# Attention tokenizer and routed experts: feats sums from a second load of the image, query chain beside pooling, eight matmuls without a reader

### What is the reference?

```python
def _L0_tok_ref(features, ...):
    x = features.reshape(b, c, h, s, w, s)
    reduce_feats = x.mean((3, 5)).reshape(b, c, hw).transpose(0, 2, 1)
    unf = x.transpose(0, 1, 2, 4, 3, 5).reshape(b, c, hw, n).transpose(0, 2, 3, 1)
    q = _ln(reduce_feats, ln_q_w, ln_q_b) @ Wq.T
    kv = _ln(unf, ln_kv_w, ln_kv_b) @ Wkv.T
    ...
    attn = jax.nn.softmax(jnp.einsum('bhpd,bhpnd->bhpn', q * scale, k), axis=-1)
    aggre = jnp.einsum('bhpn,bhpnd->bhpd', attn, v)
    ...
    return reduce_feats + aggre @ proj_w.T + proj_b
# then, with h the tokens (32 x 256 tokens of 256 channels):
h = _layernorm(h + attention(h))          # 8 heads, sigmoid gate on the output
h = _layernorm(h + experts(h))            # router, top 2 of 6, three layers each
```

### Which lines change?

- Eight pieces of an image (one chunk of 128 channels by one quarter of the pixels, 128x1024 values) are loaded a second time, into a buffer `XF` of two places, and VectorE sums the feats from there, two images ahead instead of one. Each place is refilled when its sum is done. The load of X no longer waits for the sums.
- The chain of the next image's query (turn of the feats, layer norm, turn, q, the stacking) moves to earlier places in the tail on all engines: the turn of the feats stands before the attention output, the turn of the normed query before the fourth pooling step, q before the final attention product, the first stacking before the seventh pooling step, the second before `project`. `router` and `logits` now stand together behind `project`.
- After each half of the attention output TensorE makes four 128x256 matmuls into bank 5 that nothing reads (`occupy`).
- The last two images get passes of their own (`after=False`, `more=False`), and images 0 and 1 sum the feats between the pixel statistics.

```diff
@@ -191,6 +191,7 @@
             c_eps, quarter_c = sb(one, "eps_times_c", GPQ), sb(one, "quarter_of_c", GPQ)
+            XF = sb(one, "feats_pixels", 2, PIX // QUARTERS)
             R = sb(one, "feats", CH, LOC)
...
@@ -274,6 +275,7 @@
             SPLITS = (6, 10, 13)
+            FEATS = QUARTERS * CH
             G_DVE = (5, 7)
...
@@ -285,9 +287,14 @@
                     wait(sp, s_made, at(t, QUARTERS, q + 1 - QUARTERS))
-                    wait(sp, feats_summed, at(t, QUARTERS, q + 1 - QUARTERS))
                     sp.dma_start(X[:, :, q * QP:(q + 1) * QP],
                                  x_img[t, :, :, q * QP:(q + 1) * QP]).then_inc(x_loaded[q], 16)
+
+                def load_feats(t, ahead, steps):
+
+                    for k in steps:
+                        wait(sp, feats_summed, at(t, FEATS, ahead * FEATS + k - 1))
+                        sp.dma_start(XF[:, k % 2, :], x_img[ahead:][t, :, k % CH, k // CH * QP:(k // CH + 1) * QP]).then_inc(feats_loaded[k % 2], 16)
                 def fill(b, parity):
...
@@ -328,13 +335,20 @@
                             load_raw(i + RAW_SLOTS)
+                load_feats(0, 1, range(0, 2))
                 move_splits(range(0, SPLITS[0]))
+                load_feats(0, 1, range(2, 4))
                 load_quarter(1, 0)
+                load_feats(0, 1, range(4, 6))
                 move_splits(range(SPLITS[0], SPLITS[1]))
+                load_feats(0, 1, range(6, 8))
                 load_quarter(1, 1)
                 move_splits(range(SPLITS[1], SPLITS[2]))
+                load_feats(0, 2, range(0, 2))
                 load_quarter(1, 2)
                 load_quarter(1, 3)
+                load_feats(0, 2, range(2, FEATS))
+                load_feats(0, 3, range(0, 2))
                 move_splits(range(SPLITS[2], 3 * E6))
...
@@ -342,17 +356,24 @@
                 fill(1, 1)
-                for q in range(QUARTERS):
-                    load_quarter(2, q)
+
+                def load_image(t):
+                    for q in range(QUARTERS):
+                        load_quarter(t, q)
+                    if not isinstance(t, int) or t + 1 < NB: load_feats(t, 1, range(2, FEATS))
+                    if not isinstance(t, int) or t + 2 < NB: load_feats(t, 2, range(0, 2))
+
+                load_image(2)
                 fill(2, 0)
-                for q in range(QUARTERS):
-                    load_quarter(3, q)
+                load_image(3)
                 fill(3, 1)
-                with sp.Fori(2, NB // 2) as j:
+                with sp.Fori(2, NB // 2 - 1) as j:
                     for k in range(2):
-                        for q in range(QUARTERS):
-                            load_quarter(2 * j + k, q)
+                        load_image(2 * j + k)
                         fill(2 * j + k, k)
+                for t in range(NB - 2, NB):
+                    load_image(t)
+                    fill(t, t % 2)
                 for b in range(NB, FILLS):
...
@@ -397,8 +418,8 @@
                 def turn_feats(t):
-                    wait(pe, feats_summed, at(t, QUARTERS, QUARTERS))
-                    wait(pe, s_taken, at(t, QUARTERS, 0))
+                    wait(pe, feats_summed, at(t, FEATS, FEATS))
+                    wait(pe, s_taken, at(t, QUARTERS, -1))
                     for l in range(LH):
...
@@ -406,6 +427,7 @@
                     wait(pe, qn_ready, at(t, 1, 1))
+                    wait(pe, s_taken, at(t, QUARTERS, 0))
                     for c in range(CH):
...
@@ -609,6 +631,10 @@
                     last.then_inc(ao_made, 1)
+                def occupy(n):
+                    for i in range(n):
+                        mm(halved(5)[:, i % 2, :], ident[:, :], NT[:, i % 2, :], start=True, stop=True)
+
                 def turn_h1(r):
...
@@ -662,32 +688,34 @@
                     if T: score_pair(t, PAIRS - 1)
+                    if T and more: turn_feats(t + 1)
                     if B:
                         attn_out(a, 0)
+                        occupy(4)
                         attn_out(a, 1)
+                        occupy(4)
                     if T:
                         pool_pixels(t, range(0, 2))
                         turn_scores(t, 1, r)
-                        pool_pixels(t, range(2, 4))
+                        pool_pixels(t, range(2, 3))
+                        if more: turn_qn(t + 1)
+                        pool_pixels(t, range(3, 4))
                         turn_probs(t, 1)
+                        if more: make_q(t + 1)
                     if B: attn_final(a)
                     if T:
-                        if more: turn_feats(t + 1)
                         pool_pixels(t, range(4, 6))
-                        if more: turn_qn(t + 1)
-                        pool_pixels(t, range(6, 7))
-                        if more: make_q(t + 1)
-                        pool_pixels(t, range(7, 8))
+                        if more: stack_q(t + 1, range(0, 2))
+                        pool_pixels(t, range(6, 8))
                     if B: turn_h1(a)
                     if T:
                         aggregate(t, 0)
                         aggregate(t, 1)
-                    if B: router(a)
-                    if T:
-                        if more: stack_q(t + 1, range(0, 2))
+                        if more: stack_q(t + 1, range(2, 4))
                         project(t)
-                    if B: logits(a)
-                    if T and more: stack_q(t + 1, range(2, 4))
+                    if B:
+                        router(a)
+                        logits(a)
                 turn_feats(0)
...
@@ -860,22 +889,23 @@
                     if T:
+                        if more: take_r(t + 1)
                         take_zs(t, range(0, 2))
                         exp_scores(t, 1)
-                        take_zs(t, range(2, 4))
-                        if more: take_r(t + 1)
+                        take_zs(t, range(2, 3))
+                        if more: take_qn(t + 1)
+                        take_zs(t, range(3, 4))
+                        if more: take_q(t + 1)
                         take_zs(t, range(4, 6))
-                        if more: take_qn(t + 1)
-                        take_zs(t, range(6, 7))
-                        if more: take_q(t + 1)
-                        take_zs(t, range(7, 8))
+                        if more: take_qs(t + 1, 0)
+                        take_zs(t, range(6, 8))
                     if B: take_h1(a)
-                    if T: take_agg(t)
-                    if B: take_router(a)
-                    if T and more:
-                        take_qs(t + 1, 0)
-                        take_qs(t + 1, 2)
-                    if B: exp_route(a, 0)
+                    if T:
+                        take_agg(t)
+                        if more: take_qs(t + 1, 2)
+                    if B:
+                        take_router(a)
+                        exp_route(a, 0)
                 take_r(0)
...
@@ -901,18 +932,19 @@
                 dve.memset(quarter_c[:, :], C / 4.0).then_inc(su_v, 1)
-                def sum_feats(t, q, c):
-
-                    wait(dve, x_loaded[q], at(t, 16, 16))
-                    wait(dve, r_turned, at(t, 1, 0))
-                    ins = dve.tensor_reduce(R[:, c, q * LPQ:(q + 1) * LPQ], X[:, c, q * QP:(q + 1) * QP].rearrange(
-                        "p (l n) -> p l n", n=N2), AX.X, ALU.add)
-                    if c == CH - 1:
-                        ins.then_inc(feats_summed, 1)
+                def sum_feats(t, steps):
+
+                    for k in steps:
+                        wait(dve, feats_loaded[k % 2], at(t - 1, 16 * QUARTERS, 16 * (k // CH + 1)))
+                        wait(dve, r_turned, at(t, 1, 0))
+                        dve.tensor_reduce(R[:, k % CH, k // CH * LPQ:(k // CH + 1) * LPQ], XF[:, k % 2, :].rearrange(
+                            "p (l n) -> p l n", n=N2), AX.X, ALU.add).then_inc(feats_summed, 1)
                 for q in range(QUARTERS):
+                    dve.wait_ge(x_loaded[q], 16)
                     for c in range(CH):
-                        sum_feats(0, q, c)
+                        dve.tensor_reduce(R[:, c, q * LPQ:(q + 1) * LPQ], X[:, c, q * QP:(q + 1) * QP].rearrange(
+                            "p (l n) -> p l n", n=N2), AX.X, ALU.add).then_inc(feats_summed, 1)
                 dve.wait_ge(setup_loads, SETUP_LOADS)
...
@@ -1188,6 +1220,7 @@
                             if p == 14: take_probs(t, 0)
+                            if not B and p < FEATS: sum_feats(t + 1, range(p, p + 1))
                         if B:
...
@@ -1196,39 +1229,32 @@
                         take_scores(t, QUARTERS - 1)
-                        if more: sum_feats(t + 1, 0, 0)
+                        if more: stats_r(t + 1)
                         scale_scores(t, 1)
                     if B:
                         gate_out(a, 0)
                         gate_out(a, 1)
                     if T:
```

(57 more changed lines are left out.)

### Where does the old version spend its time?

How to read it: one execution, slowest core, us unless ns; L and a number is a source line. 1 busy time by engine, 2 the same in 40 slices (tenths; PEclk the granted TensorE clock), 3 DMA queues, 4 the chain that set the end, 5 groups by cost and what they waited for, 6 DMA issues and landing times. The chain is left out here.

```text
span 3265.8 us, 60333 instructions
## 1 busy us (share of the span) xinstructions
PE 2800.3 (86%) x19420; PEld 2505.0 (77%) x19420; DVE 2187.8 (67%) x5313; ACT 1442.2 (44%) x3197; POOL 1300.2 (40%) x1954
## 2 busy tenths in 40 slices
PE   3899998899989988988898899889899897799980
PEld 2888888888888888888887888778888785677770
DVE  4466776676666666677667766776677663677775
ACT  1244444444444444444444444444444442456553
POOL 2433333333333333333333333333333332355665
PEclk8688998899889988999889988998899887899995
DMA  5522222222222222222222222222122110677768
GB/s 181 181 93 79 78 78 78 78 78 78 78 78 78 78 78 78 78 78 78 78 78 78 78 78 78 78 78 78 66 89 78 64 61 11 239 268 263 268 216 320
DMA packets 122693, 354.63 MB, mean 109 GB/s; under 512 B 20256, under 2 KB 59680, under 8 KB 118304
## 3 DMA queue, kind: packets, MB, share of 16 engines
q1 hardware_dynamic: 94032, 308.07, 27.3%
q0 software_dynamic: 13248, 36.72, 2.9%
q10 hardware_dynamic: 15344, 9.00, 0.9%
HBM read 298.66 MB, written 110.76 MB: 125 GB/s over the span
## 5 line engine op out<-in xcount | busy, mean ns | idle before, releaser
L517 PEld LDWEIGHTS bank<-attn_spread,x_turned 128*128 128x128 f32 x4096 | 579.3, 228 | 16.0 <-POOL attn_spread L1320 7.0
L517 PE MATMUL bank<-attn_spread,x_turned 128*128 128x64 f32 x4096 | 580.9, 310 | 0.0
L708 ACT ACTIVATE score_weights_or_pooled<-bank 128x512 f32<-128x512 f32 x448 | 344.4, 824 | 469.9 <-PE bank L517 458.2
L487 PE MATMUL bank<-score_weights_or_pooled,x_image 128*128 128x64 f32 x4096 | 515.2, 271 | 0.0
L1011 DVE BATCH_NORM_STATS2 bn_pixels<-x_turned 128x6 f32<-128x256 f32 x1024 | 380.2, 415 | 187.0 <-ACT x_turned L708 176.0
L487 PEld LDWEIGHTS bank<-score_weights_or_pooled,x_image 128*128 128x128 f32 x4096 | 500.5, 194 | 0.0
L708 ACT ACTIVATE x_turned<-bank 128x512 f32<-128x512 f32 x512 | 306.1, 598 | 349.1 <-PE bank L476 344.8
L1320 POOL TENSOR_TENSOR attn_spread<-attn_scaled,pixel_token_mask 128x512 f32<-128x512 f32 x128 | 164.8, 1308 | 386.5 <-DVE attn_scaled L1049 386.5
L476 PE MATMUL bank<-ident,x_image 128*128 128x128 f32 x2048 | 312.4, 276 | 1.3 <-DVE score_weights_or_pooled L1005 1.3
L908 DVE TENSOR_REDUCE feats<-x_image 128x64 f32<-128x1024 f32 x256 | 301.9, 1210 | 15.0 <-DMA x_image<-in_x 9.1
L476 PEld LDWEIGHTS bank<-ident,x_image 128*128 128x128 f32 x2048 | 253.2, 146 | 34.9 <-issue 5.0
(11 more groups left out here) (264 smaller groups left out, 5565.5 us busy)
## 6 DMA issues: line engine op xcount, KB each, us to landing
x_image<-in_x SPq DMA_DIRECT2D x128, 1024.0 KB, 5.2
layer_weights<-expert_weights_split SPq DMA_DIRECT2D x111, 512.0 KB, 6.1
rows_by_expert<-spare_rows SPq DMA_DIRECT2D x206, 264.0 KB, 5.2
rows<-rows_by_expert SPq DMA_DIRECT2D x37, 528.0 KB, 7.0
sums<-expert_sums SPq DMA_DIRECT2D x8, 2048.0 KB, 23.2
expert_weights_split<-q_masked SPq DMA_DIRECT2D x18, 512.0 KB, 3.1
out_dram<-sums ACTq DMA_DIRECT2D x8, 1024.0 KB, 5.8
bias<-in_eb SPq DMA_DIRECT2D x37, 128.0 KB, 4.5
```

Source lines behind the costliest of these rows:

```text
L487: last = mm(banks[2 + q % 2][:, (g % GPQ) * SH:(g % GPQ + 1) * SH], pixels(c, g), G[:, c, g * LPG:(g + 1) * LPG, :], start=(c == 0), stop= ...
L517: last = mm(banks[i % 2][:, (g % GPQ) * SH:(g % GPQ + 1) * SH], XT[:, g, c * P:(c + 1) * P], A[:, g, :, :], start=True, stop=True)
L708: return act.activation(out, in_, ACT.Copy)
```

### What were the times without the change?

| what | value |
|---|---|
| time, median of 3 runs | 3272.55 us (3268.5 to 3273.16) |
| the profiled execution: time, span | 3268.4 us, 3265.8 us |
| PE busy | 2800.3 us (86%) |
| DVE busy | 2187.8 us (67%) |
| ACT busy | 1442.2 us (44%) |
| POOL busy | 1300.2 us (40%) |
| mean granted TensorE clock | 0.897 |
| DMA traffic | 354.63 MB, mean 109 GB/s |
| one pass of the image loop | 78.8 us (the same L457 matmuls at 1001.41 and at 1080.21 us) |

### Faster or slower?

Change in run time: -4.3%.

| | before | after |
|---|---|---|
| time, median | 3270.53 us (3265.51 to 3273.16, 4 runs) | 3128.39 us (3124.69 to 3135.58, 4 runs) |
| ratio | | 0.957, 95% interval 0.9547 to 0.9593 |
| span, mean granted clock | 3265.8 us, 0.897 | 3122.6 us, 0.940 |
| PE busy | 2800.3 us (86%) | 2761.2 us (88%) |
| DMA traffic | 354.63 MB | 484.78 MB |

A forecast was written before the change was run, and what follows sets the result against it. TensorE was taken to set the pace, apart from a few waits. Terms 1.85 + 1.3 + 1.5 + 1.2 - 1.0 = 4.8 us an image, 3.4 kept; over 30 images 102 us, so 3170 us, range 3115 to 3240.

The forecast's parts named there:

- the clock's term: Final product's eight matmuls, 1.6 us slower behind gaps: closing the gaps should give back 1.2 us of that an image.
- The wait before the turn of the feats: TensorE before the feats' turn: making it independent of the image being pooled removes 1.85 us of wait an image.
- The wait of 1.3 us before the second turn of the probabilities: TensorE between score turn and probability turn: query work placed there removes 1.3 us of wait an image.
- Half of the 3.0 us of waits: Score weights' matmuls: last query stacking ahead of project takes a copy from VectorE's chain to the router's exponential, saving 1.5 us.
- The refills would just fit in the tail: Two small buffers, each refilled three times in an image's tail: 19 us needed, roughly 20 us estimated available.
- the estimate of 19 us: Refills in an image's tail: three times a landing of 5.2 us plus a sum of 1.2 us.
- strongest rival: Refills land later, say 7 us each; new token rows wait behind sums, images grow 1 us: 3300 us; slower 0.09.
- Eight matmuls without a reader: Unread matmuls on TensorE: cost 1.9 us and fill 0.9 us of wait, 1.0 us net cost an image.

### Why was the forecast right in sum and wrong in most of its terms?

The forecast of 3170 us was 42 us too high; the direction and the place were right. Its terms summed to 4.8 us a pass, of which it kept 3.4; the pass became 5.0 us shorter. That 4.8 is so near is luck: the clock's term was short by 2.8 us, and two others were too good by 1.2 and 1.9 us.

The main cause of the 142 us: VectorE's eight sums of the next image's feats no longer stand ahead of the turn of the feats, and three of them no longer ahead of the second half of the softmax. TensorE's waits behind them, 1.9 and 1.4 us a pass (37.0 and 26.7 us over 19.3 passes), went, and so did the wait of 0.9 us before the second half of the attention output: 4.2 us in all. With them went the stretches at half clock in the tail, so that the clock over a long pass's tail rose from 0.80 to 1.00; set against somewhat more at half clock behind the wait for the score weights, that is another 4.0 us a pass. Against both, the matmuls without a reader (four after each half of the attention output) hold TensorE for 3.8 us.

With only the query chain (normed query, q, stackings) back at its old places, and everything else of the change kept, the kernel still took 3157 us of 3272, with the clock of a tail at 1.00. Without the unread matmuls it took 3064 us of 3268, also with the clock of a tail at 1.00. So neither of these two parts is what holds the clock. Common to both are the second load, with the sums behind the softmax, and the early turn of the feats; no run took these two apart. That it is the sums rests on the waits, which the trace puts down to VectorE's feats and its softmax behind them.

- **The wait before the turn of the feats, 1.85 us a pass, would go.** Right; it is not among the waits after. (All waits were divided by 20 passes in the forecast, where the stretch holds 19.3; it is 1.9 us.)
- **The wait of 1.3 us before the second turn of the probabilities would go because query work stands in it.** It went, but not for that reason: with the query chain at its old places it stayed away. VectorE, for which TensorE waited, made three sums ahead of the softmax's second half and one inside it, and now makes only the one inside. With two more reductions put inside, 2.4 us, a wait of 1.2 us was back.
- **Half of the 3.0 us of waits within the score-weight matmuls (`make_g`) would go.** This term failed: 3.15 us a pass became 2.9 (60.9 us over 19.3 passes, 59.3 over 20.6), 0.3 us instead of 1.5. The copy taken out of the chain did shorten it: from VectorE's new tokens to the router's exponential are 2.9 us instead of 3.8. But VectorE began the tokens 1.5 us after the projection (1026.16 against 1024.63 us), where before it began at once, since the last two sums had waited 1.67 and 1.42 us for refills.
- **The refills would just fit in the tail.** They did not, by that 1.5 us. Landing took 4.3 us at the median, less than the 5.2 allowed for, but the estimate of 19 us (three times a landing and a sum) treated one place as if its three refills ran without pause; the sums of the two places alternate, and softmax, statistics and copies stand between them. The price is larger than the wait: without the refills the kernel took 3044 us, 85 us less. Of these, 15 us lie ahead of the loop and 2.3 us in each pass (75.5 instead of 77.8 us). The wait shrank by 1.3 us a pass and the clock rose from 0.96 to 0.99, 2.0 us a pass by the slices; the two add up to more than 2.3, since part of the low clock had fallen into idle time and other work of the pass took longer, so how they share the gain is open. Whether some of it is the traffic that went with the refills was not tried apart. The forecast named as its strongest rival that the refills would come so late that the new tokens wait behind the sums and the kernel becomes slower, 3300 us. It did not become slower, but the mechanism is there.
- **Eight matmuls without a reader would cost 1.9 us and fill 0.9.** The term was mis-sized by two. The count behind "x" in a line of the profile is of records, and a float32 matmul of this kernel leaves two, so that the line "x8" with 1.89 us, from which the 1.9 was taken, are four calls. Eight calls are 16 records: 3.8 us. They return little: without them a wait of 0.5 us comes back, the clock of the loop reads 0.95 instead of 0.96, and a pass takes 75.1 us instead of 77.8. So they cost 2.7 us a pass net, where 1.0 was forecast. Put into the kernel before alone, they made it 2.0% slower.
- **The clock would give back 1.2 us a pass.** It gave 4.0. The step that failed is the choice of the pass: the final product at 3.45 us instead of 1.89 came from one of the two short passes of four. The long ones had 2.64 us of wait before the turn of the feats and ran the next 14 or 17 us at half clock (32 pooling records in 6.93 us instead of 3.68). A pass was 82.8 us on the mean, not 78.8. The waits had been taken over 1600 us, the clock and the pass from 80. What is more, the 1.6 us that the term started from cost the short pass nothing: TensorE waited for the feats right behind the final product, and from its start to the turn of the feats it is 4.4 us with the slow product and 4.5 us with the quick one. The clock that did cost was that of the pooling behind the wait.

On the clock the traces say this much. In the kernel before, the granted clock fell after waits of 0.9 and 1.3 us within 12 us in the short passes, there to half for 3.4 us, and after 0.9, 1.3 and 2.6 us within 16 us in the long ones, there to half for 14 or 17 us. With the first two covered and 1.93 us left it fell in every pass, for 14 us. With a lone wait of 1.2 us in the tail it fell in about every other pass, for 3.4 us. The length of a wait alone does not give the length of the fall: with the query chain at its old places and VectorE's low part of q queued last, TensorE stood 3.6 and, 10 us later, 3.0 us in each pass, and each time the clock fell for 3.4 us only. The Trainium skill (TensorE: Matmul & The Clock Gate, "What's actually happening") has two levels, 1.2 and 2.4 GHz, chosen by how busy the engine was recently; the trace agrees on the levels, with 0.50 and 1.00 wherever the clock did not change within a slice. Why the kernel before had two long and two short passes in four, and what sets the length of a fall, was not settled by any run.

On the refills, the Trainium skill (DMA: Bandwidth & Descriptors, "Rules for kernel authors") says to issue a DMA early and wait for it late. With two places the wait cannot come late enough here: each load is issued when the sum two before its own has freed the place, so that only one sum and the work around it lie between. VectorE stood 132.4 us of 1600 for these loads, 6.4 us a pass. Not all of that lay on the path: without the refills the pass was 2.3 us shorter.

The starting passes became slower: the router's first matmul came at 248.8 us instead of 238.5, 10 us that the 5 us a pass had to pay back. Without the refills it came at 233.9 us, so the refills by the second load are what made the start slower.

### What carries over to other kernels?

Before a loop is costed, take the distance between the same instruction in several passes: where they differ, one pass is no sample. Work without a deadline (here sums for a later image) belongs behind the chain that others wait for, and its buffers need enough places for its loads to land in time; more than two places were not tried here. Unread matmuls should be tested by leaving them out; here they cost 2%, and the clock of the loop was 0.96 with them and 0.95 without.

### What did the runs show of the hardware that was not expected?

- A float32 matmul of 256 columns is two records and takes 0.46 to 0.48 us at full clock (four calls hold TensorE for 1.84 to 1.92 us).
- A wait of 1.93 us ahead of the turn of the feats was followed by 14 us at half clock in each pass (slices at 0.50 from 1152 to 1164 us in the kernel before with the unread matmuls), a lone one of 1.2 us by 3.4 us in about every other pass (0.83 over the 10 us around it, 1.00 in the passes between), and one of 3.6 us in another variant by 3.4 us.
- 130 MB more of loads (78 to 136 GB/s in the loop) left the median landing of a full quarter of an image (1024 KB) at 5.2 us.
